# Turning the context inside the first attention loop, and earlier loads and folds around three latent attentions

## The edit

- Layer 0's projection no longer turns the context; only the first two batches are rotated there (and two products of the third are begun). In `attend` of layer 0, batch b+2 is turned while batch b is attended to: 12 transposes in three groups into banks of `ps_s`, the high part copied by ScalarE straight into both halves of `k_all`, the low part by VectorE into `k_low`. Its keys and values are then not loaded from DRAM; they are still stored for the later layers.
- The weights of the first two pairs are kept in an unused part of `cT` and loaded right behind x (layer 0) or at the end of the experts before (layers 1 and 3).
- The first pair is folded in the block of the layer norm, whose PSUM shrinks from 7 banks to 3.
- In layers 1 and 3 the keys and values of the first batch are loaded during the projection.

```diff
 def load_constants(net, after):
             sp.dma_start(net.x[:], ...).then_inc(x_loaded, 16)
+            after(sp)
             sp.wait_ge(x_loaded, 16)
...
+    def add_rows(self, dve, b):
+        dve.wait_ge(self.cos_done, b + 1)
...
+        self.nc.vector.tensor_tensor(self.kv[b % self.NB][:], self.raw[:], self.turned[:], ALU.add).then_inc(self.rows_done, 1)
...
+    def turn(self, pe, b, g, bank):
+        if g == 0:
+            pe.wait_ge(self.rows_done, b + 1)
         for t in range(4):
+            last = self.nc.tensor.transpose(bank[0:DC, t * KP:(t + 1) * KP], self.kv[b % self.NB][:, 4 * g + t, :], self.net.ident[0:KP, 0:KP])
+        last.then_inc(self.turn_mm, 1)
+
+    def take_high(self, act, b, g, bank, keys):
+        act.wait_ge(self.turn_mm, self.GROUPS * b + g + 1)
...
+        for rows in (slice(0, DC), slice(DC, P)):
+            last = self.nc.scalar.activation(keys[rows, g * MC:(g + 1) * MC], bank[0:DC, 0:MC], ACT.Copy)
+        last.then_inc(self.high_done, 1)
+
+    def take_low(self, dve, b, g, bank, keys, low):
+        dve.wait_ge(self.high_done, self.GROUPS * b + g + 1)
...
+        self.nc.vector.tensor_tensor(low[0:DC, g * MC:(g + 1) * MC], bank[0:DC, 0:MC], keys[0:DC, g * MC:(g + 1) * MC].bitcast(F32),
+                                     ALU.subtract).then_inc(self.low_done, 1)
...
+class FirstBatch:
+    def load(self, sp):
+        for rows in (slice(0, DC), slice(DC, P)):
+            sp.dma_start(self.keys[rows].bitcast(F32), self.net.kv_high[0]).then_inc(self.keys_in, 16)
+        sp.dma_start(self.values[:], self.net.kv_rows[0]).then_inc(self.values_in, 16)
...
+class PairWeights:
+    def load_first(self, sp):
+        self.load(sp, 0, 0)
+        self.load(sp, 1, 1)
...
 # layer_norm
-        turn_ps = ps("turn_ps", [P, TT, 512])
+        turn_ps = ps("turn_ps", [P, 3, 512])
...
         def _(pe):
+            if fold_pe:
+                fold_pe(pe, 0)
             for t in range(TT):
                 pe.wait_ge(norm_done, t + 1)
+                if t >= 3:
+                    pe.wait_ge(taken, t - 2)
...
+            if fold_pe:
+                fold_pe(pe, 1)
...
 # project_queries
+        def fold_pe(pe, n):
+            if n == 0:
+                pe.sem_inc(b_mm, 2)
+                turn_weights(pe, 0, 0, 1)
+                fold_weights(pe, 0, 0)
+            elif not rope:
+                fold_all(pe, 0, 0)
...
-                    rotation.transpose(pe, i, 0)
                     direct(i, par, 0)
-                    rotation.transpose(pe, i, 1)
                     if more:
-                        fold_weights(i + 1, 1 - par)
-                    rotation.transpose(pe, i, 2)
+                        fold_weights(pe, i + 1, 1 - par)
                     direct(i, par, 1)
-                    rotation.transpose(pe, i, 3)
                     if more:
-                        fold_all(i + 1, 1 - par)
-                    rotation.transpose(pe, i, 4)
-                    rotation.transpose(pe, i, 5)
+                        fold_all(pe, i + 1, 1 - par)
...
 # attend
+        TURN_BANK = (0, 2, 3)
+        TURN_AFTER = ((4, 0), (7, 0), (7, 1))
+        TURN_ENDS = {(6, 0): 1, (9, 0): 2, (9, 1): 3}
...
+                    if rotation and b + 2 < B and (t, c) in TURN_ENDS:
+                        pe.wait_ge(rotation.low_done, 3 * (b + 2) + TURN_ENDS[t, c])
...
                     totals(b - 1)
+                turn(b + 2, 0)
                 values(b, 0)
                 maxima(b + 1, 4)
                 for t in (6, 7, 8):
                     scores(b, t)
                 maxima(b + 1, 5)
+                turn(b + 2, 1)
+                turn(b + 2, 2)
                 values(b, 4)
                 maxima(b + 1, 6)
...
+                    if t == 5:
+                        take_high(b + 2, 0)
+                    if t == 8:
+                        take_high(b + 2, 1)
+                        take_high(b + 2, 2)
...
                 maximum(b + 1, 2)
+                if rotation and b + 2 < B:
+                    if b:
+                        dve.wait_ge(pv_mm, TL * b)
+                    rotation.add_rows(dve, b + 2)
                 maximum(b + 1, 3)
+                take_low(b + 2, 0)
...
                 maximum(b + 1, 5)
+                take_low(b + 2, 1)
+                take_low(b + 2, 2)
                 maximum(b + 1, 6)
+                if rotation and b + 3 < B:
+                    rotation.multiply_cos(dve, b + 3)
...
+                    if t == 5 and rotation and b + 3 < B:
+                        rotation.multiply_sin(pool, b + 3)
...
 # run_experts, at the end of its queue of loads
+            if after:
+                after(sp)
```

More of the change, by code:

```diff
@@ L99, in __init__ @@
         self.cos, self.sin = sb("cos", [KP, NK, DC]), sb("sin", [KP, NK, DC])
[L101 to L108, removed]
@@ L126, in load @@
[L126 to L132, removed]
+        self.raw, self.turned = sb("raw", [KP, NK, DC]), sb("turned", [KP, NK, DC])
+        self.kv = [sb(f"kv{i}", [KP, NK, DC]) for i in range(self.NB)]
+        self.tables_in, self.ctx_in = sem("tables_in"), sem("ctx_in")
@@ L133, in early, with load_tables @@
+        self.sin_done, self.cos_done, self.rows_done = sem("sin_done"), sem("cos_done"), sem("rows_done")
+        self.turn_mm, self.high_done, self.low_done = sem("turn_mm"), sem("high_done"), sem("low_done")
+        self.rows_out, self.high_out, self.low_out = ([sem(f"{n}_out{i}") for i in range(self.NB)] for n in ("rows", "high", "low"))
+    def load_tables(self, sp):
         sp.dma_start(self.cos[:], self.net.inp["kv_cos"].rearrange("(p t) d -> p t d", t=NK)).then_inc(self.tables_in, 16)
@@ L149, in wait_stores @@
-    def wait_stores(self, sp):
[L150 to L188, removed]
@@ L226, in layer_norm, with load, multiply_sin @@
-def layer_norm(net, tag, early):
+    def load(self, sp, b):
+        if b:
+            sp.wait_ge(self.rows_done, b)
+        sp.dma_start(self.raw[:], self.net.inp["ctx_512"][b].rearrange("(p t) d -> p t d", t=NK)).then_inc(self.ctx_in, 16)
+    def multiply_sin(self, pool, b):
+        if b == 0:
+            pool.wait_ge(self.tables_in, 32)
+        pool.wait_ge(self.ctx_in, 16 * (b + 1))
+        if b:
+            pool.wait_ge(self.rows_done, b)
+        HD = self.HD
+        self.nc.gpsimd.tensor_tensor(self.turned[:, :, 0:HD], self.raw[:, :, HD:DC], self.sin[:, :, 0:HD], ALU.mult)
+        self.nc.gpsimd.tensor_tensor(self.turned[:, :, HD:DC], self.raw[:, :, 0:HD], self.sin[:, :, HD:DC],
+                                     ALU.mult).then_inc(self.sin_done, 1)
@@ new lines, in store_keys @@
+    def store_keys(self, sp, b, high, low):
+        sp.wait_ge(self.high_done, self.GROUPS * (b + 1))
+        sp.dma_start(self.net.kv_high[b], high[0:DC].bitcast(F32)).then_inc(self.high_out[b % self.NB], 16)
+        sp.wait_ge(self.low_done, self.GROUPS * (b + 1))
+        sp.dma_start(self.net.kv_low[b], low[0:DC].bitcast(F32)).then_inc(self.low_out[b % self.NB], 16)
+    def wait_stores(self, sp):
+        for i in range(self.NB):
+            for s in (self.rows_out, self.high_out, self.low_out):
+                sp.wait_ge(s[i], 16 * len(range(i, B, self.NB)))
@@ L253, in _ @@
             for t in range(TT):
+                if t == 5 and fold_dve:
+                    fold_dve(dve, 0)
                 nc.vector.bn_stats(stats[:, t, :], net.x[:, t, :]).then_inc(stats_done, 1)
@@ L346, in early, with turn_weights @@
+                rotation.load(sp, 0)
             if rope:
                 sp.dma_start(tab[:], net.inp["q_tab"]).then_inc(tab_in, 16)
-            load(sp, 1, 1)
-        layer_norm(net, tag + "n", early)
         ps_rT, ps_wo = ps("ps_rT", [P, 512]), ps("ps_wo", [P, 512])
-        ps_b, ps_q = ps("ps_b", [P, 2, 512]), ps("ps_q", [P, 2, 512])
+        ps_b = ps("ps_b", [P, 2, 512])
+        ps_a = None if rope else ps("ps_a", [P, 512])
+        def turn_weights(pe, i, par, nth):
+            pe.wait_ge(w_in[par], 16 * NLOAD * nth)
+            pe.wait_ge(m_out, i + 1)
+            for a in (0, 1):
+                for z in range(KT):
+                    last = nc.tensor.transpose(ps_wo[:, a * D + z * P:a * D + (z + 1) * P], wo[:, par, a, z, :], net.ident[:])
+            last.then_inc(wo_mm, 1)
+            pe.wait_ge(c_out, i + 1)
+            pe.sem_inc(waited, 1)
+            for a in (0, 1):
+                for z in (0, 1):
+                    nc.tensor.transpose(ps_rT[0:R, (2 * a + z) * AQ:(2 * a + z + 1) * AQ], wqr[:, par, a, z, :],
+                                        net.ident[0:AQ, 0:AQ])
+            for a in (0, 1):
+                last = nc.tensor.transpose(ps_rT[0:R, 4 * AQ + a * DC:4 * AQ + (a + 1) * DC], wkr[:, par, a, :],
+                                           net.ident[0:DC, 0:DC])
+            last.then_inc(rT_mm, 1)
@@ new lines, in fold_all @@
+        def fold_all(pe, i, par):
+            pe.wait_ge(c_out, i + 2)
+            pe.wait_ge(b_out, i + 2)
```

(144 more changed lines are left out.)

397 lines of the change are left out of this document (175 added, 222 removed).

## The program it belongs to

```python
kv_rope = kv_c * cos[None] + _rotate_half(kv_c) * sin[None]   # (16, 1500, 64), the same for layers 0, 1, 3
q_hk  = (hidden_q @ Wq.T).reshape(b, s, H, K)                 # H = 16, K = 128, s = 56
q_big = jnp.einsum('bshk,hkq->bshq', q_hk, w_kc_q)            # layers 1, 3: q_big is rotated as well
q_r   = jnp.einsum('bshq,hqr->bhsr', q_big, W_qr)
k_r   = jnp.einsum('bld,hdr->bhlr', kv_rope, W_kr)
attn  = jax.nn.softmax(jnp.einsum('bhsr,bhlr->bhsl', q_r, k_r), axis=-1)
ctx_c = jnp.einsum('bhsl,bld->bhsd', attn, kv_rope)
out   = jnp.einsum('bhsd,hkd->bshk', ctx_c, w_kc_kv).reshape(b, s, H * K) @ Wo.T
...
x = x + attention0(layernorm(x)); x = x + experts0(layernorm(x)); x = x + attention1(layernorm(x)); ...
```

## The kernel as it stood

| | before |
|---|---|
| median of 3 runs | 2697.2 us |
| the profiled execution | 2691.61 us |
| its span | 2689.8 us |
| PE busy | 2397.5 us (89%) |
| DVE busy | 1545.2 us (57%) |
| ACT busy | 1052.2 us (39%) |
| POOL busy | 1257.4 us (47%) |

### One profiled run, no edit

How to read it: one execution, slowest core, us unless ns; L and a number is a source line. 1 busy time by engine, 2 the same in 40 slices (tenths; PEclk the granted TensorE clock), 3 DMA queues, 4 the chain that set the end, 5 groups by cost and what they waited for, 6 DMA issues and landing times. The chain is left out here.

```text
span 2689.8 us, 35792 instructions
## 1 busy us (share of the span) xinstructions
PE 2397.5 (89%) x12167; PEld 1716.9 (64%) x12167; DVE 1545.2 (57%) x1790; ACT 1052.2 (39%) x2069; POOL 1257.4 (47%) x728
## 2 busy tenths in 40 slices
PE   5757999998599979979999987896799799999878
PEld 3544666665599976646666656655766466666567
DVE  4555676774444446757676744443477577676434
ACT  2433455453245432225445441232322245455335
POOL 1214777774133324547777750000255377777513
PEclk8777999999699989979999997657899799999979
DMA  4664223220244432032323200001320423222023
GB/s 121 196 180 95 67 66 78 55 68 3 67 114 114 116 87 55 27 74 70 76 57 80 62 13 10 31 31 45 91 59 14 90 54 80 66 67 68 1 76 111
DMA packets 147972, 190.70 MB, mean 71 GB/s; under 512 B 70090, under 2 KB 115300, under 8 KB 147844
## 3 DMA queue, kind: packets, MB, share of 16 engines
q1 hardware_dynamic: 147844, 189.03, 27.8%
HBM read 154.64 MB, written 19.66 MB: 65 GB/s over the span
## 5 line engine op out<-in xcount | busy, mean ns | idle before, releaser
L919 DVE TENSOR_REDUCE L_neg_max<-L_ps_max 128x1 fp32r<-128x1500 f32 x327 | 562.7, 1721 | 395.9 <-PE L_ps_max L788 392.7
L975 POOL TENSOR_TENSOR L_total<-L_total,L_prob 125x896 f32<-125x896 f32 x288 | 611.2, 2122 | 41.6 <-ACT net_hT L890 0.4
L890 ACT ACTIVATE L_prob<-L_ps_s 125x448 f32<-125x448 f32 x864 | 399.9, 563 | 344.1 <-PE L_ps_s L816 343.9
L814 PE MATMUL L_ps_s<-L_q,L_k_all 128*125 128x448 f32 x1152 | 426.6, 370 | 0.0
L825 PE MATMUL L_ps_v<-L_prob,L_kv 125*64 125x448 f32 x1728 | 354.3, 545 | 0.0
L788 PE MATMUL L_ps_max<-L_k_all,L_q 128*128 128x500 f32 x981 | 303.8, 419 | 49.8 <-DMA L_k_all<-kv_high 38.1
L788 PEld LDWEIGHTS L_ps_max<-L_k_all,L_q 128*128 128x128 f32 x981 | 179.8, 196 | 173.7 <-issue 95.6
L975 POOL TENSOR_TENSOR L_total<-L_prob 125x896 f32<-125x896 f32 x48 | 109.6, 2282 | 315.8 <-ACT L_prob L890 315.8
L814 PEld LDWEIGHTS L_ps_s<-L_q,L_k_all 128*125 128x125 f32 x1152 | 217.7, 189 | 31.1 <-issue 6.3
L825 PEld LDWEIGHTS L_ps_v<-L_prob,L_kv 125*64 125x64 f32 x1728 | 115.6, 136 | 178.8 <-issue 151.6
L816 PE MATMUL L_ps_s<-net_h_high,net_h_low 65*125 65x448 f32 x576 | 213.4, 370 | 0.0
(11 more groups left out here) (407 smaller groups left out, 4330.4 us busy)
## 6 DMA issues: line engine op xcount, KB each, us to landing
L_k_all<-kv_high SPq DMA_DIRECT2D x96, 375.0 KB, 6.5
L_kv<-kv_rows SPq DMA_DIRECT2D x48, 375.0 KB
L0f_gate<-gates SPq DMA_DIRECT2D x72, 224.0 KB, 3.6
net_h_high<-L_q SPq DMA_DIRECT2D x48, 224.0 KB
net_h_low<-kv_low SPq DMA_DIRECT2D x24, 375.0 KB
L_k_low<-kv_low SPq DMA_DIRECT2D x24, 375.0 KB
L3f_gate<-gates SPq DMA_DIRECT2D x16, 448.0 KB, 3.7
rope_raw<-in_ctx SPq DMA_DIRECT2D x16, 375.0 KB
```

Source lines behind the costliest of these rows:

```text
L814: nc.tensor.matmul(ps_s[0:KP, (n - 1) % 4, 0:CH], k_all[b % 3][:, t * KP:(t + 1) * KP], net.q[:, b, c * CH:(c + 1) * CH], start=True, stop ...
L890: nc.scalar.activation(prob[(TL * b + t) % NP][:, c * CH:(c + 1) * CH], ps_s[0:KP, (halves(b, t, c) - 1) % 4, 0:CH], ACT.Exp).then_inc(exp ...
L919: nc.vector.tensor_reduce(neg_max[b % 2][:, j:j + 1], three, AX.XY, ALU.max, negate=True).then_inc(max_done, 1)
L975: nc.gpsimd.tensor_tensor(total[b % 2][:], prob[TL * b % NP] if t == 1 else total[b % 2][:], prob[(TL * b + t) % NP], ALU.add).then_inc(po ...
```

## Expected

Layer 0's projection was taken as bound by the turning chain of copy, subtraction and transpose, not TensorE; its attention loop by TensorE. Sum: -73 + 31 + 10 - 32 - 19 - 8 = -91 us, so 2606 us, range 2565 to 2652.

## On the chip

Run time went down by 3.8%.

The kernel after takes 2591.76 us, the median of 4 runs (2590.63 to 2600.62), against 2694.53 us before (here the median of 4 runs): a ratio of 0.9623, interval 0.9595 to 0.9652. The forecast was 2606 us, with a range of 2565 to 2652. The profiled execution has a span of 2590.7 us against 2689.8.

A forecast was written before the change was run, and what follows sets the result against it.

The forecast's parts named there:

- The step that taking the turns out frees TensorE of the transposes and of its waits for their copies and subtractions: Layer 0's projection: removing the turns saves 35.9 us of transposes and 37.2 us of idle time ahead of them, 73 us.
- The step that the turns come back in the full loop: Layer 0's attention loop: 168 transposes at 0.187 us cost 31 us, plus 10 us of waits for 14 batches.
- The step that the first fold beside the norm gives 12 us in layer 0 and 10 us in each of layers 1 and 3: Layer norms of three attentions: folding beside the norm, weights already there, saves 32 us in all.
- The step that the early first keys give 19 us in layers 1 and 3 and about 8 us in layer 0: Attention starts: first-key waits go, 19 us in layers 1 and 3; layer 0's 19.0 us wait leaves about 8 us gain.
- The strongest way to be slower: Layer 0's loop: late subtractions and banks cost 10 us per batch, 140 us lost against 132 gained, 2705 us; slower given 0.06.

## Afterwards

### Why the forecast came out right, and where its reasons failed

**The main cause.** Layer 0's projection, from its first to its last product, fell from 143.1 to 72.3 us once the context's turning was taken out, with its work on the engines and its traffic on the DMA queue; that is 70.8 of the 99.1 us that the two spans differ. With the turning moved and the loads, folds and first keys back in their old blocks (only the second pair's weights stayed ahead of the tables and contexts) the stage was 72.2 us and the kernel took 2631.15 us, a ratio of 0.9781 (0.9754 to 0.9808). Layer 1 then began 72.4 us earlier than before; with the full change it was 74.5 us. The early loads, the fold's new place and the early first keys give 2.1 us more in layer 0, and 12.9 and 11.1 us in layers 1 and 3. These two come from one trace each; in four traces with the same code layer 1 took 648.5 to 651.5 us and layer 3 752.3 to 758.2 us.

**The step that taking the turns out frees TensorE of the transposes and of its waits for their copies and subtractions, 35.9 + 37.2 = 73 us.** The size was right (70.8 us), the mechanism was half of it. The kernel before with its stores cut to a twelfth, all turning kept, still needed 117.4 us. The kernel after, with only the turning's traffic put back in much the old forms and no transposes, needed 143.9 us, where the old stage took 143.1. So two limits lay above each other: the queue with all its traffic at about 144, and the engines' chain with the context loads still there at 117. The trace put 29.6 us of TensorE's waits down to VectorE's subtraction, but other links of the same chain waited for DMA: GpSimd 105.5 us for contexts and VectorE 18.0 us for stores. A change that had taken the turning off the engines and left the traffic there would, by that run, have gained nothing in this stage. That this change takes away both is why the simple subtraction fitted, and that much of it was luck. What remained ran at a granted clock of 0.93 instead of 0.75; how much that gave was not separated.

**The step that the turns come back in the full loop, with 31 us for the transposes and 10 us of waits.** Too large by 19 us over the loop: the 15 intervals between the copies of its products grew from 382.9 to 404.7 us, by 21.8. The transposes were priced at 0.187 us each from a stage with a mean granted clock of 0.75; at clock 1.00 they took 17.4 us for 128, 0.136 us. The split was wrong too: leaving the transposes out brought the loop from 404.7 to 397.5 us only, so 7.2 us are theirs, and 14.6 us belong to the work that the other engines took over and to the banks held for it, which was not separated. The forecast took VectorE and GpSimd to have slack at 34.77 and 36.89 us of 50; they are now at 41.18 and 41.75 us. With the transposes left out TensorE had gaps of 8.3 us in 300, and its weight loads waited 18.0 us and its products 7.8 us of 380 for VectorE's maxima. So these engines are the next limit, directly below TensorE.

**The step that the first fold beside the norm gives 12 us in layer 0 and 10 us in each of layers 1 and 3.** In layer 0 the first product came 16.9 us earlier, but 14.6 us of it came with the loads and the fold still in their old blocks. SyncE had been held up issuing the second pair's weights behind the context loads until 26.8 us, and with it the start of the next block: the fold began at 28.2 us, and at 18.1 us in that kernel, where these weights stand ahead of the contexts and only one context is loaded at first. Another 3.7 us were the first turned batch's wait and transposes ahead of the first product. Early loads and fold add 2.3 us. In layers 1 and 3 the way from the statistics to the first copy fell by 7.7 and 6.8 us; in layer 1, 29.2 us with the full change became 36.2 us with the loads alone put back and 39.5 us with loads and fold put back. The early loads give 7.0 us of that. The fold's place gives 3.3 us, but some 2.5 us of these are a wait for a table that only that last arrangement had; against the kernel before, with the loads in the norm's block in both, it is 0.7 us (36.9 to 36.2). So the step was too large by 2.3 and 3.2 us, and it is the early loads that pay and hardly the fold's place.

**The step that the early first keys give 19 us in layers 1 and 3 and about 8 us in layer 0.** From the last copy of the projection to the first maximum, layer 1 went from 9.0 to 2.7 us and layer 3 from 8.9 to 2.7, together 12.5 us; the way from there to the first copy of products grew by 1.1 and 0.7 us, so 10.7 us are left of the 19. What was priced was a wait of 9.6 us, but 2.7 us between the blocks stayed with the keys loaded ahead. In layer 0 the gain is 13.7 us, and the way from the first maximum to the first copy, which now has the first turns in it, grew by 5.2 us, which leaves 8.5 us.

**The sum.** -17 -71 -8 +22 in layer 0 is -74 us, and -13, -1 and -11 in the others give -99 us, where the forecast had -91. Its errors on the loop (19 us too dear) and on the folds and keys in layers 1 and 3 (14 us too much) partly offset each other, which is luck; the measured 2591.76 us lies in the range. The strongest way to be slower that it named, ten microseconds more per batch, was far off: a batch took 1.5 us more.

### What to carry to other kernels

When a stage shows two chains that leave together, an engines' chain and a queue's, a wait's releaser names only the last link: put each back alone before saying what held the stage. Price work that moves into a full loop at the durations of that loop's clock, and look at all engines there: an engine that is busy 0.74 of the time and stands in a chain of waits is not free. Count the bytes and the shapes on the one queue, too, for a queue that is held up also holds up the end of its block.

### What the runs showed of the hardware

- Transfers of 125 rows used few of the DMA engines. With the turning's traffic put back into the kernel after as eight of them per pair of heads, the projection moved 136 GB/s at a mean share of 0.40 while TensorE waited 83.0 us for data in the same queue; with four of the eight as 64 rows of 6 KB, the same bytes went at 181 GB/s and a share of 0.66, and the projection fell from 171.7 to 143.9 us. The order on the queue was changed with it. The Trainium skill, "DMA: Bandwidth & Descriptors", section "Why a DMA increments its semaphore by 16 and not by 1", says that a copy uses the largest number of engines up to 16 that divides the outermost dimension of both its sides. That gives 5 of 16 engines for 125 rows and 16 for 64. The trace agrees: from 100 to 109 us, when only copies of 125 rows were under way, the mean share was 0.32, and 5/16 is 0.31. By the page's 27 GiB/s per engine (section "Specifications") five engines would give an estimated 145 GB/s; the stretch moved 129 GB/s. No run here kept the order and changed only the rows.
- Issuing a DMA isn't free when the queue is behind: SyncE's issue of the second pair's first weight load took 0.47 us with little ahead of it and 3.15 us behind two tables and two contexts of 125 rows, and SyncE was through with its block at 26.8 us instead of 16.6. The first is the kernel with the turning moved and the loads in their old block, the second the kernel before.
- VectorE's product with the cosine table took 940 ns (median) beside the projection and takes 2500 ns in the attention's loop, where GpSimd is adding for most of the time (before, then after):

```profile
L181 DVE TENSOR_TENSOR net_cT<-rope_raw,rope_cos x16: 940/940/1746, 41.3 to 185.7; 125x768 f32<-125x768 f32 x16
```

```profile
L130 DVE TENSOR_TENSOR rope_raw<-rope_raw,rope_cos x16: 941/2500/2539, 30.3 to 487.0; 125x768 f32<-125x768 f32 x16
```

  The Trainium skill, "SBUF — State Buffer", section "SBUF: two separate sides", says that a VectorE operation with two SBUF inputs and a GpSimd operation that reads SBUF exclude each other on a shared pair of ports for the whole instruction. The trace agrees in that the excess of 1.56 us is less than one of GpSimd's additions (2.16 us on the profile's page after). In the loop without the transposes, where the product began at another point of these additions, its median was 1.40 us. No run moved the product on purpose, so this stays a reading and not a test.
